# Pairs of graphs through four layers: the orders of four engines, the banks and the buffer places laid out anew

## The diff under test

The operations are the same ones, and the loads keep their order among each other. The lists of TensorE, VectorE, ScalarE and GpSimd are put into another order, each TensorE task gets a bank anew, and the buffers of the sizes split, split half, wide, middle and narrow get their places anew. Two stores move in the queue against two loads. No function changes. Of the lists these parts are shown:

```diff
-    mixer:0@0 keep_warm:0@1 neighbors:0@1 self:0@2 aggregate:0@3 neighbors:1@4 neighbors:2@5 neighbors:3@6 aggregate:1@7 aggregate:2@0
-    self:1@1 self:2@3 self:3@2 aggregate:3@4 mixer:1@5 mixer:2@6 mixer:3@7 neighbors:4@1 neighbors:5@0 neighbors:6@3
-    aggregate:4@5 make_g:0@6 neighbors:7@1 flip_x1:0@7 aggregate:5@0 mixer:4@3 self:4@4 self:5@2 aggregate:6@5 mixer:5@6
...
-    gather_one_a:4@1 gather_zero:2@3 hop_one:4@6 hop_one:5@4 gather_one_b:5@2 gather_one_a:5@3 flip_x3:6@6 flip_x3:7@0
-    hop_zero:3@5 gather_zero:3@1 hop_two_b:6@7 hop_two_a:6@4 hop_two_a:7@2 gather_zero:4@3 spread_scores:6@6 hop_two_b:7@0
-    hop_zero:4@5 hop_zero:5@1 spread_scores:7@6 hop_one:6@4 gather_one_b:6@7 gather_one_a:6@0 gather_zero:5@2 hop_one:7@5
-    gather_one_b:7@6 gather_one_a:7@3 hop_zero:6@1 gather_zero:6@4 hop_zero:7@0 zero_a:7@7 zero_b:7@5"""
+    mixer:0@0 keep_warm:0@7 neighbors:0@1 self:0@2 aggregate:0@3 neighbors:1@4 neighbors:2@5 self:1@6 aggregate:1@7
+    aggregate:2@0 neighbors:3@1 mixer:1@3 mixer:2@2 mixer:3@4 self:2@5 aggregate:3@1 self:3@7 neighbors:4@3 mixer:4@6
+    neighbors:5@2 neighbors:6@0 aggregate:4@5 flip_x1:0@3 make_g:0@2 make_scores:0@0 aggregate:5@1 neighbors:7@5
+    aggregate:6@7 mixer:5@0 keys:0@2 self:4@3 aggregate:7@5 self:5@4 flip_x1:1@6 mixer:6@0 mixer:7@2 weigh:0@3 values:0@1
...
+    hop_zero:3@7 gather_zero:3@6 hop_two_a:6@1 hop_two_a:7@5 hop_two_b:6@0 hop_two_b:7@2 spread_scores:6@7 gather_zero:4@3
+    spread_scores:7@4 hop_zero:4@6 hop_zero:5@7 hop_one:6@0 gather_one_a:6@1 gather_one_b:6@2 gather_zero:5@5
+    gather_one_a:7@4 gather_one_b:7@6 hop_one:7@3 hop_zero:6@7 gather_zero:6@0 hop_zero:7@1 zero_a:7@2 zero_b:7@5"""
 
...
 DVE_ORDER = """
...
-    split_xw2:6 bias_scores:7 split_xw2:7 bias_zero:4 sum_out:4 bias_zero:5 stats_out:4 invert_rows:6 moments_out:4
-    sum_one:6 sum_out:5 invert_rows:7 stats_out:5 sum_one:7 bias_zero:6 moments_out:5 sum_out:6 stats_out:6 bias_zero:7
-    moments_out:6 sum_b:7 sum_a:7 make_b:7 make_a:7"""
...
+    invert_rows:5 split_x3T:7 bias_zero:3 sum_one:5 sum_out:3 bias_scores:6 stats_out:3 bias_scores:7 moments_out:3
+    split_xw2:6 split_xw2:7 bias_zero:4 sum_out:4 bias_zero:5 stats_out:4 invert_rows:6 moments_out:4 sum_one:6 sum_out:5
+    invert_rows:7 stats_out:5 sum_one:7 bias_zero:6 moments_out:5 sum_out:6 stats_out:6 bias_zero:7 moments_out:6 sum_b:7
+    sum_a:7 make_b:7 make_a:7"""
...
 ACT_ORDER = """
...
-    copy_one:5 round_hop:4 round_x3T:6 round_x3T:7 round_hop:5 make_out:2 round_xw2:6 sum_edges:6 exp_edges:6 round_xw2:7
-    make_out:3 round_edgesT:6 sum_edges:7 exp_edges:7 copy_one:6 round_edgesT:7 round_hop:6 copy_one:7 make_out:4
-    round_hop:7 make_out:5 make_out:6"""
...
+    make_out:0 round_x3T:6 round_xw2:5 sum_edges:5 make_out:1 round_hop:2 round_edgesT:4 exp_edges:5 copy_one:3 copy_one:4
+    round_edgesT:5 round_hop:3 round_x3T:7 round_hop:4 copy_one:5 make_out:2 round_hop:5 round_xw2:6 sum_edges:6 round_xw2:7
+    exp_edges:6 sum_edges:7 make_out:3 round_edgesT:6 exp_edges:7 round_edgesT:7 copy_one:6 round_hop:6 make_out:4
+    copy_one:7 round_hop:7 make_out:5 make_out:6"""
...
 POOL_ORDER = """
...
-    split_adjT:3 split_adjT:4 split_wv:0 mask_adj:1 floor_degree:1 floor_degree:2 split_two:0 sum_x1:0 split_xT:4 split_xT:5
-    split_xT:6 floor_degree:3 root_x1:0 floor_degree:4 split_xT:7 split_mixer:1 split_mixer:2 split_adjT:5 sum_x1:1
...
+    split_adjT:3 split_adjT:4 split_wv:0 mask_adj:1 floor_degree:1 split_two:0 sum_x1:0 floor_degree:2 split_xT:4 split_xT:5
+    split_xT:6 root_x1:0 split_xT:7 split_mixer:1 floor_degree:3 floor_degree:4 sum_x1:1 split_adjT:5 split_mixer:2
...
 SP_ORDER = """
...
-    load_x:7 load_masks:7 load_adj_c:2 load_adj_c:3 load_adj_c:4 store:0 load_adj_c:5 load_adj_c:6 store:1 load_adj_c:7
-    store:2 store:3 store:4 store:5 store:6 store_b:7 store_a:7"""
+    load_x:7 load_masks:7 load_adj_c:2 load_adj_c:3 load_adj_c:4 store:0 load_adj_c:5 store:1 store:2 load_adj_c:6
+    load_adj_c:7 store:3 store:4 store:5 store:6 store_b:7 store_a:7"""
...
 UNIT_WIDE = """
-    two_in:0@0 g_in:0@1 w1_in:0@1 w2_in:0@0 wk_in:0@1 w2_sums:0@1 hidden:0@1 hidden:1@1 hidden:2@0 hidden:3@1 hidden:4@0
-    hidden:5@1 hidden:6@0 hidden:7@1"""
+    two_in:0@0 g_in:0@1 w1_in:0@1 w2_in:0@0 wk_in:0@1 w2_sums:0@1 hidden:0@1 hidden:1@0 hidden:2@1 hidden:3@0 hidden:4@1
+    hidden:5@0 hidden:6@1 hidden:7@0"""
...
```

More of the change, by code:

```diff
@@ L26 @@
 PE_ORDER = """
-    mixer:0@0 keep_warm:0@1 neighbors:0@1 self:0@2 aggregate:0@3 neighbors:1@4 neighbors:2@5 neighbors:3@6 aggregate:1@7 aggregate:2@0
-    self:1@1 self:2@3 self:3@2 aggregate:3@4 mixer:1@5 mixer:2@6 mixer:3@7 neighbors:4@1 neighbors:5@0 neighbors:6@3
-    aggregate:4@5 make_g:0@6 neighbors:7@1 flip_x1:0@7 aggregate:5@0 mixer:4@3 self:4@4 self:5@2 aggregate:6@5 mixer:5@6
-    keys:0@1 flip_x1:1@7 make_scores:0@3 weigh:0@4 mixer:6@6 mixer:7@1 keys:1@3 flip_x1:2@7 self:6@4 self:7@6 weigh:1@0
@@ L31 @@
[L31 to L45, removed]
@@ new lines @@
+    aggregate:2@0 neighbors:3@1 mixer:1@3 mixer:2@2 mixer:3@4 self:2@5 aggregate:3@1 self:3@7 neighbors:4@3 mixer:4@6
+    neighbors:5@2 neighbors:6@0 aggregate:4@5 flip_x1:0@3 make_g:0@2 make_scores:0@0 aggregate:5@1 neighbors:7@5
+    aggregate:6@7 mixer:5@0 keys:0@2 self:4@3 aggregate:7@5 self:5@4 flip_x1:1@6 mixer:6@0 mixer:7@2 weigh:0@3 values:0@1
+    values:1@4 keys:1@6 flip_x1:2@3 flip_x1:3@0 self:6@7 self:7@6 weigh:1@3 make_bias:0@0 keys:2@7 spread:1@2 keys:3@3
+    weigh:2@0 flip_x1:4@5 values:2@6 flip_x1:5@7 weigh:3@2 gather_w:1@0 keys:4@3 keys:5@5 weigh:4@2 spread:3@0 values:3@7
@@ new lines @@
+    weigh:5@1 make_mean:0@3 mix:0@5 spread:5@4 values:4@2 mix:1@1 hidden_b:0@0 gather_w:3@3 hidden_a:0@4 hidden_b:1@5
+    flip_x1:6@1 gather_w:5@3 hidden_a:1@6 flip_x1:7@7 keys:6@4 flip_h_a:0@0 flip_h_b:0@1 mix:2@3 weigh:6@6 values:5@4
+    flip_h_b:1@5 project:0@0 mix:3@1 hidden_b:2@2 flip_h_a:1@6 keys:7@4 hidden_a:2@3 weigh:7@7 project:1@0 hidden_b:3@5
+    flip_h_b:2@1 spread:7@6 mix:4@4 convolve:0@3 convolve:1@2 mix:5@7 hidden_b:4@0 values:6@6 flip_h_a:2@1 gather_w:7@4
+    hidden_a:3@3 values:7@2 flip_x3:0@7 hidden_a:4@4 hidden_a:5@1 project:2@6 hop_two_b:0@2 flip_h_b:3@3 hidden_b:5@4
@@ new lines @@
+    flip_h_b:4@5 flip_h_a:3@0 flip_x3:1@7 flip_h_a:4@6 mix:6@3 mix:7@1 hop_two_a:0@5 convolve:2@4 flip_h_b:5@0 hidden_b:6@6
+    hop_two_a:1@3 hidden_a:6@7 hidden_a:7@4 hop_two_b:1@0 flip_h_a:5@1 hidden_b:7@7 spread_scores:0@6 project:3@4
+    flip_h_a:6@7 flip_h_b:6@6 project:4@1 project:5@4 convolve:3@6 flip_h_a:7@1 convolve:4@7 flip_h_b:7@2 gather_one_a:0@5
+    gather_one_b:0@0 project:6@3 spread_scores:1@4 convolve:5@6 project:7@7 flip_x3:2@1 flip_x3:3@2 hop_one:0@3
+    hop_two_a:2@6 hop_two_b:2@4 convolve:6@7 convolve:7@1 gather_one_b:1@2 flip_x3:4@3 hop_one:1@0 hop_two_b:3@5
@@ new lines @@
+    gather_one_a:1@7 hop_two_a:3@1 hop_two_b:4@0 gather_zero:0@3 hop_zero:0@4 hop_two_a:4@6 flip_x3:5@2 spread_scores:2@7
+    spread_scores:3@1 spread_scores:4@5 hop_zero:1@4 gather_zero:1@7 hop_one:2@3 hop_two_a:5@1 flip_x3:6@2 hop_two_b:5@5
+    gather_one_b:2@4 gather_one_a:2@7 gather_one_a:3@3 gather_one_b:3@0 spread_scores:5@6 hop_zero:2@2 hop_one:3@4
+    hop_one:4@7 gather_zero:2@6 gather_one_b:4@1 gather_one_a:4@5 hop_one:5@2 gather_one_b:5@4 flip_x3:7@0 gather_one_a:5@3
+    hop_zero:3@7 gather_zero:3@6 hop_two_a:6@1 hop_two_a:7@5 hop_two_b:6@0 hop_two_b:7@2 spread_scores:6@7 gather_zero:4@3
@@ L51 @@
+    spread_scores:7@4 hop_zero:4@6 hop_zero:5@7 hop_one:6@0 gather_one_a:6@1 gather_one_b:6@2 gather_zero:5@5
+    gather_one_a:7@4 gather_one_b:7@6 hop_one:7@3 hop_zero:6@7 gather_zero:6@0 hop_zero:7@1 zero_a:7@2 zero_b:7@5"""
 DVE_ORDER = """
     count_edges:0 invert_count:0 split_first_b:0 split_first_a:0 make_dn:0 split_wb:0 sum_degree:0 split_wa:0
-    invert_degree:0 split_xwb:0 count_edges:1 add_x1:0 count_edges:2 count_edges:3 count_edges:4 split_xwb:1 split_xwb:2
+    invert_degree:0 split_xwb:0 add_x1:0 count_edges:1 split_xwb:1 count_edges:2 count_edges:3 count_edges:4 split_xwb:2
@@ L59 @@
[L59 to L78, removed]
@@ L79 @@
-    moments_out:2 sum_one:5 split_x3T:6 split_x3T:7 bias_zero:3 sum_out:3 bias_scores:6 stats_out:3 moments_out:3
-    split_xw2:6 bias_scores:7 split_xw2:7 bias_zero:4 sum_out:4 bias_zero:5 stats_out:4 invert_rows:6 moments_out:4
-    sum_one:6 sum_out:5 invert_rows:7 stats_out:5 sum_one:7 bias_zero:6 moments_out:5 sum_out:6 stats_out:6 bias_zero:7
-    moments_out:6 sum_b:7 sum_a:7 make_b:7 make_a:7"""
+    make_dn:1 add_x1:1 make_dn:2 invert_degree:2 stats_x1:0 moments_x1:0 add_x1:2 sum_degree:3 split_xwb:4 sum_degree:4
@@ new lines @@
+    split_xwb:5 split_xwb:6 invert_degree:3 count_edges:5 invert_degree:4 split_bias:0 invert_count:5 add_x1:3 stats_x1:1
+    moments_x1:1 copy_scores:0 count_edges:6 count_edges:7 invert_count:6 split_g:0 split_x1T:0 invert_count:7 sum_degree:5
```

(75 more changed lines are left out.)

67 lines of the change are left out of this document (32 added, 35 removed).

## The computation

```python
# layer 0
out = relu(concat([x, (adj @ x) / max(sum(adj, -1), 1e-6)]) @ W.T)
# layer 1
w = 1/16 * mask * sum(q * (adj @ (k * mask)), -1);  out = softmax(w)[:, None] * (x @ Wv)
# layer 2, H = (adj != 0), Dn and Be inverse degrees
h = relu(Dn * (H @ (Be * (H.T @ (x @ W1.T)))) + b1);  h = layer_norm(h, gamma, beta)
out = Dn * (H @ (Be * (H.T @ (h @ W2.T)))) + b2 + x
# layer 3, three hops
e = leaky_relu(sj[None, :] + si[:, None] + ab);  A = adj * exp(e);  T = A / (sum(A, -1) + 1e-12)
out = relu(x @ Wk[0] + (T @ x) @ Wk[1] + (T @ T @ x) @ Wk[2] + bk)
# after each: x = layer_norm(x + out)
```

## Baseline

| | |
|---|---|
| median of 3 runs | 209.43 us (208.83 to 209.63) |
| profiled execution, span of its slowest core | 206.6 us (all cores 206.1 to 206.6) |
| TensorE matmul busy | 195.9 us, 95%, 1525 matmuls |
| VectorE busy | 160.4 us, 78% |
| ScalarE busy | 146.4 us, 71% |
| GpSimd busy | 146.9 us, 71% |
| mean granted TensorE clock | 0.985 to 0.990 of full |
| chain that ended last | TensorE 81%, DMA 5%, VectorE 5%, SPq 4% |

### Its profile

One profiled execution on the slowest core, in us unless ns is written; L12 is line 12 of the kernel. 1 busy time (PEld: TensorE's weight loads), 2 busy tenths in 40 slices (PEclk: granted clock), 3 DMA queues, 4 the chain that ended last, 5 costly groups with the idle time before them and its releaser, 6 DMA issues.

```text
span 206.6 us, 4810 instructions; the slowest of 8 cores (206.1 to 206.6 us)
## 1 busy us (share of the span) xinstructions
PE 195.9 (95%) x1525; PEld 188.6 (91%) x1525; DVE 160.4 (78%) x527; ACT 146.4 (71%) x322; POOL 146.9 (71%) x260
## 2 busy tenths in 40 slices
...
DMA packets 10261, 14.62 MB, mean 71 GB/s; under 512 B 1398, under 2 KB 5884, under 8 KB 10236
## 3 DMA queue, kind: packets, MB, share of 16 engines
...
## 4 chain that ended last, share of the span: by engine, by line
PE 81%; DMA 5%; DVE 5%; SPq 4%; POOL 2%; issue 1%; POOLq 0%
PE bank L818 22%; PE bank L819 21%; PE bank L820 21%; DMA adj_in<-in_nodes_t 5%; PE bank L939 4%; PE bank L980 3%; PE bank L838 3%; PE bank L999 3%; SPq L614 2%; SPq L562 1%; PE bank L970 1%; PE bank L1049 1%; PE bank L848 1%; SPq L558 1%; POOL units_middle L766 1%
## 5 line engine op out<-in xcount | busy, mean ns | idle before, releaser
L818 PE MATMUL bank<-w_hi,units_split 128*128 128x256 f32 (+1 forms) x160 | 50.3, 314 | 1.6 <-DVE w_lo L1332 0.9
L819 PE MATMUL bank<-w_lo,units_split 128*128 128x256 f32 (+1 forms) x160 | 48.7, 305 | 0.0
L820 PE MATMUL bank<-w_hi,units_split 128*128 128x256 f32 (+1 forms) x160 | 48.7, 304 | 0.0
L818 PEld LDWEIGHTS bank<-w_hi,units_split 128*128 128x128 f32 x160 | 30.2, 189 | 3.0 <-DVE w_lo L1332 1.1
L820 PEld LDWEIGHTS bank<-w_hi,units_split 128*128 128x128 f32 x160 | 30.1, 188 | 1.4
L819 PEld LDWEIGHTS bank<-w_lo,units_split 128*128 128x128 f32 x160 | 30.2, 188 | 1.0
L742 POOL TENSOR_TENSOR rstd<-variance_eps,minus_half 128x2 f32<-128x2 f32 x39 | 27.3, 700 | 3.1
L1160 ACT ACTIVATE units_middle<-units_middle,offset,rstd 128x256 f32<-128x256 f32 x48 | 26.0, 592 | 4.3 <-POOL offset L745 4.1
L1370 DVE TENSOR_TENSOR units_split<-bank,units_split 128x512 fp32r<-128x512 f32 x32 | 21.5, 681 | 5.3 <-ACT units_split L1150 5.2
L1385 DVE BATCH_NORM_STATS2 stats<-units_middle 128x6 f32<-128x256 f32 x48 | 17.4, 410 | 4.1 <-POOL units_middle L766 4.1
L818 PE MATMUL bank<-wk_hi,units_split 128*128 128x256 f32 x64 | 18.4, 288 | 0.0
...
## 6 DMA issues: line engine op xcount, KB each, us to landing
...
```

What stands on the lines that cost most here:

```text
L818: pe.matmul(dst, rows[0], columns[0], start=start, stop=False)
L819: pe.matmul(dst, rows[0], columns[1], start=False, stop=False)
L820: return pe.matmul(dst, rows[1], columns[0], start=False, stop=stop)
```

## Measured

New time over old: 1.0207, so slower.

The changed kernel takes 214.02 us (median of 4 runs, 212.71 to 214.72) against 209.35 us before. The ratio is 1.0207, 95% interval 1.017 to 1.0244: slower by 4.7 us. Ratios are taken without two slow runs, in which cores had a lower granted clock: one of the 22 of the kernel before (212.83 us), one of the 10 of the last experiment (234.07 us).

What follows compares the result with a forecast made beforehand. The prediction took TensorE's stream of products, then a tail of VectorE, as the bound. Its terms, 0.24 - 0.4 + 0.2, came to about zero, giving 209.5 us, between 208.3 and 211.3 us.

Steps and rivals of the forecast that it cites:

- TensorE's stream is the bound: TensorE, first product to last ones: 0.118 us per product, every product kept, no shortening except by its waits.
- The wait for the first weights: TensorE's wait of 0.9 us for the first split weights: stays, as the work ahead keeps its order.
- The wait of 0.7 us for the fifth pair's split input: TensorE before neighbors:4: stays, with as many products ahead and split_xT:4 still behind split_two and sum_x1:0 on GpSimd.
- the tail is as long as before: VectorE from bias_zero:4 at 187.44 us to the last normalization at 203.90 us: same work in the same sequence.
- `bias_zero:4` comes 0.24 us later: Start of VectorE's tail: TensorE has 90 products behind hop_zero:4 instead of 92, so 2 x 0.118 = 0.24 us later.
- `hop_one:7` behind `gather_one:7`: Near the end: copy_one:7 comes later, covered by row inversion and one pair's statistics before sum_one:7; up to 0.4 us either way.
- The mixers' products can move ahead: TensorE: mixer:1 to mixer:3 move about 3.6 us ahead, to near 19.7 us, with inputs seemingly ready.
- the sixth load of adjacency columns can stand behind a store: load_adj_c:6 now stands behind store:2, with little room.
- Small new waits of 0 to 1 us: Waits made by the new order itself: 0 to 1 us expected, entered in the sum as 0.2 us.
- The strongest way to the other side: Crowded middle, banks and places dealt anew: products wait 2 us for ScalarE or VectorE, 211.4 us; slower by over 0.5%: 0.29.

Runs made afterwards that it cites:

- the last experiment: The kernel before, with lower_hop:6 moved ahead of root_out:4 on GpSimd and round_hop:7 ahead of make_out:4 on ScalarE: 210.73 us, ratio 1.0045.

## Afterwards

### Why the prediction was wrong

The prediction was 209.5 us, between 208.3 and 211.3, most likely no change. Measured were 214.02 us against 209.35, ratio 1.0207 (1.017 to 1.0244).

**The main cause.** VectorE and GpSimd exclude each other here when VectorE's instruction has two inputs in SBUF, and whichever starts second is held up until the other's instruction has ended. What is held up is the last instruction of `sum_out` (VectorE, 128x512, both inputs in SBUF, 0.69 us undisturbed). In the kernel before, VectorE was first, or GpSimd's instruction was nearly over; the new orders let GpSimd's 1.3 us subtractions (`lower_hop:5`, `lower_hop:6`) start 0.07 to 0.08 us ahead of it in `sum_out:3` and `sum_out:5`, and the 0.7 us `weigh_edges:7` 0.04 us ahead in `sum_out:4`. The three went from 0.92, 0.69 and 0.69 us to 1.76, 1.76 and 1.25 us (in the order named). Letting GpSimd go second at `sum_out:3` and `sum_out:5`, with all the work done, took the ratio from 1.0207 to 1.0081; giving also the tiny `mask_w`, held up twice as well, one input instead of two (without the product with an all-ones mask), took it to 1.0034. So 1.7 of 2.1% come from this (1.6 of 1.9 if all are set against the same 209.97 us), with the new banks and places kept, which are therefore not the cause. In the other direction, one such collision forced on the kernel before cost 0.45% (1.0014 to 1.0076). The Trainium skill, page SBUF — State Buffer, section "SBUF: two separate sides", says that VectorE and GpSimd share a pair of ports as an exclusive lock, taken for a whole instruction by whichever starts first, and that VectorE needs it with two SBUF inputs against a GpSimd instruction that reads SBUF. The traces agree: near the end of the changed kernel, `sum_out`'s instruction started second four times and ended 0.54 to 0.56 us after GpSimd's each time.

Point by point:

- *TensorE's stream is the bound and can't get shorter.* Right: 171 products in 20 us where nothing waits, 170 before.
- *The wait for the first weights doesn't depend on the change.* Right; it scatters between 0.9 and 2.7 us over the cores, and the longest one fell on the core that was slowest after. *The wait of 0.7 us for the fifth pair's split input stays.* It was read from one core, and the other seven had none (0.03 us between the products). In the new order TensorE starts `neighbors:4` 0.15 us after `split_xT:4` ends on all eight cores, with a gap of 0.3 us on five of them and 0.5 to 1.06 us on the rest.
- *Behind `bias_zero:4` VectorE has the same work in the same sequence, so the tail is as long as before.* This is the step that failed. The sequence is the same and its length isn't: 16.46 us before, 17.97 us after. The durations were taken from rows as if they belonged to the instruction alone. They belong to it and to what GpSimd does at that moment. The same step, applied to `sum_out:3` ahead of that stretch, missed another 0.8 us, which TensorE waited out before `spread_scores:6` (0.9 us).
- *`bias_zero:4` comes 0.24 us later, by two products.* True by count, and swamped: on core 4 it came 4.25 us later, of which 1.82 us are the later first product. Behind that product core 4 needed 12.4 us to `mixer:1`, with a granted clock of 0.83 from 10 to 20 us, and core 7 11.1 us, with 1.00.
- *`hop_one:7` behind `gather_one:7`, covered by the inversion and one pair's statistics.* Right: VectorE went from the statistics straight into `sum_one:7` without idle time.
- *The mixers' products can move ahead, the sixth load of adjacency columns can stand behind a store.* Right in effect: the load was not waited for, nor were `mixer:1` to `mixer:3`. `mixer:4`, which also moved ahead, cost 0.4 and 0.2 us on two cores and nothing on the others.
- *Small new waits of 0 to 1 us, taken as 0.2 us in the sum, with 0.4 us taken off for a copy that could go either way.* Mis-sized, and both terms were set to the favourable side: the new waits are 3.1 us on a core without the long first wait, and nothing was gained by the copy. Of these, 1.6 us stand before `zero_a:7`, 0.8 us before `spread_scores:6`. Both are VectorE's delay passed on: between the starts of `bias_zero:4` and `sum_one:7`, whose result the last products need, VectorE lost 1.6 us. With GpSimd put second at `sum_out:3` and `sum_out:5` the wait before `spread_scores:6` is gone, and the gap before `zero_a:7` is 0.3 us, less than the 0.5 us of the kernel before.
- *The strongest way to the other side: waits for ScalarE or VectorE in the crowded middle, 2 us, 211.4 us.* The right engine, but 3.1 us instead of 2, for a reason that it did not name, and mostly not in the middle but in the last 30 us, where VectorE works nearly without a gap and a stretched instruction is paid nearly in full.

Not settled: what is left after the two repairs, 0.34%, whose interval nearly reaches zero. Two gaps go with it: the one of 0.3 us before `neighbors:4`, and one of 0.34 us before `keys:6`, in every variant of the new orders and not in the old ones, which no neighbour on GpSimd goes with (VectorE's split comes right behind ScalarE's rounding there, so the order is the likely reason; it wasn't tried). Together they are about as long as the 0.6 us by which the median core is still longer (207.45 us against 206.85 us); that they are the cause was not tried.
